# Attention with mixture of experts: a 32-row band per head, and paired products for the row maximum

## The edit

- Queries and keys are stored in device memory as one band of 32 rows per head: three rows per channel (24), a mask row, two rows for the maximum, zeros. A tile of queries holds four heads' bands; a head's keys lie in their own band, the other 96 rows are zero.
- The product for the maximum uses the first 25 rows of one head's band; two heads go into the two banks of one PSUM tile, and one reduction takes both. A step of it is one block of 128 queries of four heads. There are two such tiles (four banks).
- The transposed product still uses 128 rows; three banks in rotation serve it, the turned maxima and the experts' first layer. They had four.
- The lead is 8 groups instead of 6. The value product comes one group late instead of two, between the third and fourth transposed product. The values with their ones have two buffers.
- The front takes a batch's moments one batch ahead, the epsilon moves into the square root's bias, and the normalised rows are written where they stay. GpSimd fills constant rows in device memory by four DMAs and writes the mask row of each batch. Loads of four heads take 5 DMAs instead of 11.
- At the end, the attention's output is added in one step instead of two, and the last two batches are combined in another order.

```diff
-LEAD = 6
+LEAD = 8
+QUAD = 4
+STRIP = P // QUAD
+ROW_MASK = 3 * DH
+NR_MAX, NR_EXP = ROW_MASK + 1, ROW_MASK + 3
...
-        bA = [ps(f"bA{n}") for n in range(4)]
-        bD = [ps(f"bD{n}") for n in range(3)]
+        bX = [ps(f"bX{n}") for n in range(3)]
+        bD = [ps(f"bD{n}", (P, 2, 512)) for n in range(2)]
         bPV = ps("bPV")
...
             def load_quad(b, u, q):
+                h0 = u * UH + QUAD * q
+                sp.dma_start(Q[u][:, q, :].bitcast(F32), q_rows[b, h0:h0 + QUAD].rearrange("h r t -> (h r) t")
+                             ).then_inc(s_load[u][q], 16)
+                for h in range(QUAD):
+                    sp.dma_start(K[u][STRIP * h:STRIP * (h + 1), QUAD * q + h, :].bitcast(F32), k_rows[b, h0 + h]
                                  ).then_inc(s_load[u][q], 16)
...
             def scores_max(s):
-                q, head = (s // 4) % 2, s % 4
-                for k in range(TT):
+                q, k = (s // TT) % 2, s % TT
+                for pair in range(2):
                     take()
-                    nc.vector.tensor_reduce(nmax[q][:, k, head:head + 1], bank()[:], AX.X, ALU.max, negate=True
+                    nc.vector.tensor_reduce(nmax[q][:, k, 2 * pair:2 * pair + 2], bank()[:], AX.X, ALU.max, negate=True
                                             ).then_inc(s_dd, 1)
...
-                nc.vector.memset(var[q][:], 0.0)
-                dve.wait_ge(s_chain, b * F + 2)
-                nc.vector.tensor_scalar(var[q][:], mv[q][:, :, 1], EPS, None, ALU.add).then_inc(s_var, 1)
...
             def free():
-                wait(pe, s_dd, d.value(-2))
-                return bD[d.since % 3]
+                wait(pe, s_dd, d.value(-1))
+                return bD[d.value() % 2]
...
+            def next_x():
+                wait(pe, s_xd, x.value(-2))
+                return bX[x.value() % 3]
...
-            def scores_for_max(b, u, s, first, n):
-                for k in range(first, first + n):
-                    done(nc.tensor.matmul(free()[:], Q[u][:, s // 2, k * P:(k + 1) * P], K[u][:, s, :], start=True, stop=True))
+            def scores_for_max(b, u, s, pair):
+                q, k = s // TT, s % TT
+                to = free()
+                for n in range(2):
+                    h = 2 * pair + n
+                    rows_used = slice(STRIP * h, STRIP * h + NR_MAX)
+                    last = nc.tensor.matmul(to[:, n, :], Q[u][rows_used, q, k * P:(k + 1) * P], K[u][rows_used, QUAD * q + h, :],
+                                            start=True, stop=True)
+                done(last)
...
+            def scores(b, g, h):
+                filled(nc.tensor.matmul(next_x()[:], K[u][:, QUAD * q + h, j * P:(j + 1) * P], Q[u][:, q, :],
+                                        start=True, stop=True))
...
             def group(b, g, last=False, first=False):
-                ahead(0, 2)
-                if g >= 2:
-                    with_v(b, g - 2)
-                if new_maxima:
-                    maxima(b * HALVES + g // 4 + 1, (g // 4 + 1) % 2, b * GB + g)
-                ahead(2, 1)
-                scores(b, g, 0, 2, new_maxima, last)
-                ahead(3, 1)
-                scores(b, g, 2, 2, new_maxima, last)
+                if g % 4 == 1 and not (last and g // 4 == 3):
+                    maxima(b * HALVES + g // 4 + 1, (g // 4 + 1) % 2)
+                scores(b, g, 0)
+                ahead(0)
+                scores(b, g, 1)
+                ahead(1)
+                scores(b, g, 2)
+                if g > 0:
+                    with_v(b, g - 1)
...
+                scores(b, g, 3)
```

More of the change, by code:

```diff
@@ L60 @@
 COMBINED_BY_POOL = 2
[L61 to L67, removed]
+N_CONST, N_LATER = 8, 3
+WR_DMAS, LOAD_DMAS, MAX_DMAS = 4, 5, 4
+ZERO_DMAS, ROW_DMAS = 10, 4
+D_FIRST = (LEAD + 4) * 2
+D_TURN = GB * 2 + 4
 D_EXPERTS = 2 * 2 * NCH
-assert D_TURN % 3 == 0 and D_EXPERTS % 3 == 0
+assert D_FIRST % 2 == 0 and D_TURN % 2 == 0 and D_EXPERTS % 2 == 0
 D_EXPERTS_FROM = D_FIRST + EXPERTS_FROM * D_TURN + D_TURN
@@ L83, in value, with x_filled, maxima_taken @@
         return self.count + k
+def x_filled(b, g):
+    n = b * GB + g
+    experts_before = sum(n > (turn + 1) * GB + 3 for turn in range(EXPERTS_FROM, EXPERTS_TO))
+    return 1 + 4 * (n + 1) + (n + 3) // 4 + 2 * HC * NCH * experts_before
+def maxima_taken(m):
+    return x_filled(0, 4 * (m - 1)) + 1 if m else 1
 BETWEEN = [("rows", 0), ("rows", 1), ("results", 0), ("rows", 2), ("results", 1), ("results", 2)]
@@ L123, in build @@
         K = [sb(f"K{u}", [P, UH, T], F32R) for u in range(UNITS)]
-        Q = [sb(f"Q{u}", [P, UH // 2, T], F32R) for u in range(UNITS)]
-        zeros4 = sb("zeros4", [4, 2, T], F32R)
+        Q = [sb(f"Q{u}", [P, 2, T], F32R) for u in range(UNITS)]
         probs = sb("probs", [P, 8, T])
-        v_aug = sb("v_aug", [P, TT, H, 32])
+        v_aug = [sb(f"v_aug{q}", [P, TT, H, 32]) for q in range(2)]
         nmax = [sb(f"nmax{q}", [P, TT, 4]) for q in range(2)]
@@ L148, in build @@
                  for w in range(2) for q in range(2)}
-        xst = [xe[:, TT * q:TT * (q + 1), :] for q in range(2)]
         xT = [ye[:, TT * q:TT * (q + 1), :].rearrange("p n c -> p (n c)") for q in range(2)]
-        tail = probs[0:5, 0:2, :]
+        row_ones, row_zeros = probs[:, 0, :], probs[:, 1, :]
         scan, rank = (wfc[q][:].rearrange("p (n e) -> p n e", e=E) for q in range(2))
@@ L158, in build @@
         mv = [sb(f"mv{q}", [P, TT, 2]) for q in range(2)]
-        var = [sb(f"var{q}", [P, TT]) for q in range(2)]
+        eps = sb("eps", [P, 1])
         std = [sb(f"std{q}", [P, TT]) for q in range(2)]
@@ L185, in build @@
         s_fill = sem("s_fill")
+        s_padded = sem("s_padded")
+        s_ones = sem("s_ones")
         s_rows = sem("s_rows")
-        s_xin = [sem("s_xin0"), sem("s_xin1")]
+        s_xin = [sem(f"s_xin{b}") for b in range(B)]
         s_var = sem("s_var")
+        s_eps = sem("s_eps")
         s_std = sem("s_std")
@@ L200, in build @@
         s_mask = sem("s_mask")
-        s_wr = [sem("s_wr0"), sem("s_wr1")]
+        s_wm = [sem("s_wm0"), sem("s_wm1")]
+        s_wr = [sem(f"s_wr{b}") for b in range(B)]
         s_prefix = sem("s_prefix")
@@ L275, in _, with load_x @@
         def _(sp):
[L276 to L279 removed]
+            def load_x(b):
+                sp.dma_start(rows(acc, b), rows(x_v, b)).then_inc(s_xin[b], 16)
+            load_x(0)
             sp.dma_start(ident[:], ident_d).then_inc(s_ident, 16)
[L281 removed]
+            load_x(1)
             for t, src in ((wq_s, wq), (bq_s, bq), (wk_s, wk), (bk_s, bk)):
@@ L287, in _ @@
             sp.dma_start(bo_s[:], bo.to_broadcast([P, C])).then_inc(s_const, 16)
-            sp.dma_start(tail, tail_d).then_inc(s_later, 16)
+            for b in range(2, B):
+                load_x(b)
             for t, src in ((prefix, prefix_d), (keys, keys_d), (wo_s, wo)):
@@ L349, in _ @@
-            write_stacks(B - 1, 1)
-            for q in range(2):
-                load_quad(0, 1, q)
+                for w, stack in ((0, q_rows), (1, k_rows)):
+                    three = stack[b, :, 0:ROW_MASK, :].rearrange("h (c r) t -> h c (r t)", r=3)
+                    sp.dma_start(three[:, :, 0:2 * T], parts[w, q].rearrange("p s t -> p (s t)")).then_inc(s_wr[b], 16)
+                    sp.dma_start(three[:, :, 2 * T:3 * T], parts[w, q][:, HI[w], :]).then_inc(s_wr[b], 16)
+            def load_quad(b, u, q):
+                h0 = u * UH + QUAD * q
+                if u == 0 and q == 0:
+                    sp.wait_ge(s_wr[b], WR_DMAS * 16)
+                    sp.wait_ge(s_wm[b % 2], b // 2 * 16 + 16)
+                sp.dma_start(Q[u][:, q, :].bitcast(F32), q_rows[b, h0:h0 + QUAD].rearrange("h r t -> (h r) t")
+                             ).then_inc(s_load[u][q], 16)
+                for h in range(QUAD):
+                    sp.dma_start(K[u][STRIP * h:STRIP * (h + 1), QUAD * q + h, :].bitcast(F32), k_rows[b, h0 + h]
+                                 ).then_inc(s_load[u][q], 16)
@@ new lines, in max_rows @@
+            def max_rows(u, q, m):
+                sp.wait_ge(s_xd, maxima_taken(m))
+                for h in range(QUAD):
+                    at = STRIP * h + ROW_MAX
+                    sp.dma_start(Q[u][at:at + 2, q, :].bitcast(F32), nmT[q][2 * h:2 * h + 2, :].bitcast(F32)
+                                 ).then_inc(s_nq[q], 16)
+            for b in range(3):
+                write_stacks(b, b % 2)
+            sp.wait_ge(s_rows, ROW_DMAS * 16)
+            sp.wait_ge(s_padded, UNITS)
@@ L352, in _ @@
+            load_quad(0, 0, 0)
+            for b in range(3, 6):
+                write_stacks(b, b % 2)
+            load_quad(0, 0, 1)
+            for b in range(6, B):
+                write_stacks(b, b % 2)
+                load_quad(0, 1, b % 2)
+            for q in range(2):
                 max_rows(0, q, q)
-            for q in range(2):
-                sp.wait_ge(s_wr[q], B // 2 * WR_DMAS * 16)
```

(185 more changed lines are left out.)

195 lines of the change are left out of this document (71 added, 124 removed).

## The program it belongs to

```python
xn = layernorm(x)
# attention
scores = einsum('bthd,bshd->bhts', q, k) * 8 ** -0.5      # q, k, v: xn @ w.T + b
scores = where(xn[:, :, 0] != 0 (as key mask), scores, -inf)
attn = einsum('bhts,bshd->bthd', softmax(scores), v) @ wo.T + bo
# experts: 4096 tokens, top 2 of 8, rank within the expert < 1280
h = gelu(einsum('ecd,edh->ech', exp_batches, c_fc) + fc_bias)
exp_out = einsum('ech,ehd->ecd', h, c_proj) + proj_bias
out = x + attn + einsum('nec,ecd->nd', cb_weight, exp_out)
```

## Baseline

| what | value |
|---|---|
| time, median of 3 | 650.19 us |
| the profiled execution's own time | 655.98 us |
| its span in the trace | 654.2 us |
| TensorE busy (matmul) | 604.5 us, 92% |
| VectorE busy | 473.1 us, 72% |
| ScalarE busy | 396.6 us, 61% |
| GpSimd busy | 226.0 us, 35% |
| chain that ended last | PE 71%, DVE 13%, POOL 9%, issue 4% |
| mean granted clock of TensorE | 0.966 of full |

### Profiler output for the unedited kernel

The page is one execution under the profiler, slowest core; times in us unless marked ns, Lnnn a source line. Parts: engine busy times, 40 slices in busy tenths (PEclk is TensorE's granted clock), DMA queues, the critical chain, the costliest instruction groups (busy, mean ns, idle before and its releaser), DMA issues.

```text
span 654.2 us, 9955 instructions
## 1 busy us (share of the span) xinstructions
PE 604.5 (92%) x3474; PEld 380.5 (58%) x3474; DVE 473.1 (72%) x904; ACT 396.6 (61%) x781; POOL 226.0 (35%) x218
## 2 busy tenths in 40 slices
PE   2785999699999999999999999999999999999981
PEld 1442555355555557975569855589555797555521
DVE  6878989888898984159872289921788415988856
ACT  2762377367676778437774476764667843776770
POOL 9774511877773030000030000300002001777775
PEclk9997799799999999999999999999999999999995
DMA  3775236133322261112431121511225111442141
GB/s 87 258 249 196 99 146 204 34 88 112 98 85 66 72 148 42 41 41 71 116 73 47 50 72 53 148 41 41 70 74 148 42 41 49 122 105 68 50 130 48
DMA packets 59563, 60.91 MB, mean 93 GB/s; under 512 B 9541, under 2 KB 44357, under 8 KB 59514
## 3 DMA queue, kind: packets, MB, share of 16 engines
q1 hardware_dynamic: 53722, 46.49, 24.7%
q0 software_dynamic: 5792, 13.79, 6.9%
HBM read 33.87 MB, written 25.18 MB: 90 GB/s over the span
## 4 chain that ended last, share of the span: by engine, by line
PE 71%; DVE 13%; POOL 9%; issue 4%; DMA 1%; ACT 1%; POOLq 0%; DVEq 0%
PE bD L910 16%; PE bPV L947 15%; PE bA L934 13%; PE bD L1040 11%; POOL hid L520 5%; POOL xn_all L520 4%; DVE nmax L737 4%; PE bA L1028 3%; PE bA L1032 3%; PE bA L1029 3%; PE bD L956 2%; PE bA L918 2%; DVE xe L677 2%; PE bD L969 1%; DVE acc L808 1%
## 5 line engine op out<-in xcount | busy, mean ns | idle before, releaser
L737 DVE TENSOR_REDUCE nmax<-bD 128x1 f32<-128x512 f32 x512 | 338.9, 687 | 39.3 <-PE bD L910 38.2
L596 ACT ACTIVATE probs<-bA 128x512 f32<-128x512 f32 x512 | 263.9, 601 | 80.5 <-PE bA L934 79.9
L910 PE MATMUL bD<-K,Q 128*128 128x512 f32 x512 | 203.0, 440 | 3.7 <-DVE nmax L737 2.3
L934 PE MATMUL bA<-Q,K 128*128 128x512 f32 x512 | 160.4, 396 | 0.4 <-ACT probs L596 0.4
L910 PEld LDWEIGHTS bD<-K,Q 128*128 128x128 f32 x512 | 97.7, 193 | 104.5 <-DVE nmax L737 86.9
L947 PE MATMUL bPV<-probs,v_aug 128*32 128x512 f32 x1024 | 137.0, 607 | 0.5 <-ACT probs L596 0.5
L934 PEld LDWEIGHTS bA<-Q,K 128*128 128x128 f32 x512 | 96.5, 189 | 21.9 <-ACT probs L596 3.8
L510 POOL TENSOR_TENSOR wfc_hi<-wfc,ones 128x512 fp32r<-128x512 f32 x8 | 10.3, 1282 | 282.6 <-DMA pjb<-in_pjb 282.6
L1040 PE MATMUL bD<-wpj,hid 128*128 128x128 f32 x640 | 73.4, 275 | 0.0
L1040 PEld LDWEIGHTS bD<-wpj,hid 128*128 128x128 f32 x640 | 72.4, 192 | 0.0
L787 DVE TENSOR_TENSOR ye<-bD,pjb 128x512 f32<-128x512 f32 (+1 forms) x24 | 14.5, 603 | 79.6 <-PE bD L1040 79.6
(11 more groups left out here) (105 smaller groups left out, 475.5 us busy)
## 6 DMA issues: line engine op xcount, KB each, us to landing
slot_x<-hid POOLq DMA_DIRECT2D x10, 512.0 KB, 3.5
xe<-slot_x SPq DMA_DIRECT2D x8, 640.0 KB, 4.6
slot_y<-ye SPq DMA_DIRECT2D x8, 640.0 KB, 3.7
q_parts<-hid SPq DMA_DIRECT2D x8, 512.0 KB
k_parts<-hid SPq DMA_DIRECT2D x8, 512.0 KB
Q<-q_parts SPq DMA_DIRECT2D x32, 128.0 KB
K<-k_parts SPq DMA_DIRECT2D x64, 64.0 KB
Q<-q_parts SPq DMA_DIRECT2D x64, 64.0 KB
```

What stands on the lines that cost most here:

```text
L596: nc.scalar.activation(probs[:, (g % 2) * 4 + h, :], bA[h][:], ACT.Exp, scale=SCALE).then_inc(s_exp, 1)
L737: nc.vector.tensor_reduce(nmax[q][:, k, head:head + 1], bank()[:], AX.X, ALU.max, negate=True).then_inc(s_dd, 1)
L910: done(nc.tensor.matmul(free()[:], Q[u][:, s // 2, k * P:(k + 1) * P], K[u][:, s, :], start=True, stop=True))
L934: nc.tensor.matmul(bA[h][:], K[u][:, 4 * q + h, j * P:(j + 1) * P], Q[u][:, 2 * q + h // 2, :], start=True, stop=True).then_inc(s_st, 1)
```

## Measured

New time over old: 1.1118, so slower.

The changed kernel takes 725.79 us (median of 10 runs) against 653.03 us for the kernel before in the same runs: ratio 1.1118, 95% interval 1.1089 to 1.1148. It is 11% slower. The profiled execution has a span of 727.1 us, 72.9 more than the 654.2 of before. Five of the 15 executions of the changed kernel took 735 to 742 us at a lower mean clock of TensorE (0.943 to 0.950 against 0.958 to 0.965), and some of the experiments' did likewise; medians and ratios are without them.

The account below looks back on a forecast made before the run. TensorE was taken to bound attention, with VectorE close behind. 100 groups at 0.24 gave 24 us, the front about 3.5, the reordered end perhaps 2; 650 - 30 gave 620 us, range 596 to 672.

Parts of the forecast that it names:

- the two pairs at 0.46 us: Attention group: the four products for the maximum as two overlapping row-band pairs, 0.46 us instead of 0.92.
- the group at 2.8: One attention group on TensorE: 0.99 + 0.92 + 0.46 + 0.20 + 0.24 = 2.8 us, from 3.04.
- the four new changes at 0.06 each: Attention group: array shape changes six times instead of twice; each new change put at 0.06 us, by judgement.
- The slower case in the prediction: Attention: each new shape change costs 0.20, group 3.37 us, 100 groups add 33, about 677 us; chance of slower 0.29.
- Row bands overlap: TensorE, products for the maximum: row bands assumed to overlap as the four column strips do, 0.46 us instead of 0.92.
- The reduction over 1024 columns: VectorE, attention group: two reductions over 1024 columns need about 2.4 us, so VectorE no longer holds the pairs back.
- The front was to gain 3.5 us: Front, before attention: the variance step goes, 0.44 us a batch, about 3.5 us in all.
- the 100 groups ahead of the last expert's store: Attention: only about 100 of 128 groups count, as gathers behind that store run to 637.5; 100 x 0.24 = 24 us.
- The reordered combination: End of the kernel: combining in another order gives perhaps 2 us.

## Afterwards

### Why the prediction was wrong

**Main cause.** The kernel went from 653.0 to 725.8 us, and the largest single cause lies in attention's groups. The change puts the four products for the row maximum on row bands of the array, in two pairs, each framed by full-array work. That adds four changes of the array's shape to every group, and each change between full array and row bands costs 0.20 us. A group went from 3.04 to 3.39 us, some 44 us over 128 groups. With the products for the maximum alone put back on the full array, everything else as changed, the group took 3.06 us and the kernel 695.0, so 31 of the 73 us came back. In the traces attention took 34.6 us less, although a wait of 6.7 us of another kind falls into that run, and the end behind the last value product took 4.0 more. With the bands kept but both pairs of a group side by side, which makes four changes of shape instead of six, the two groups read took 2.76 and 2.96 and the kernel 687.3. The banks were shared out alike in all three kernels, so fewer banks do not explain the difference. The other 42 us have other causes (below).

**The step that failed.** The prediction took the two pairs at 0.46 us in a group instead of 0.92 for four products, and the group at 2.8 instead of 3.04. It read 0.20 us as the price of going back from the value product's column strips to the full array, and then took the four new changes at 0.06 each, by judgement, since short bands have little to load. No row stood behind the 0.06. They cost 0.20 each, also with 25 rows to load, in both directions: 0.43 for a transposed product of 0.23, and 0.43 for a pair of 0.23. So a group gained 0.46 on the pairs and paid 0.80 for the changes. The Trainium skill, TensorEngine Tiling (Array Packing), Key Properties, says that changing the tiling mode, and not just the tile, drains the engine; the traces agree, since four bands in a row paid the 0.20 once. The slower case in the prediction, 3.37 us a group, was met within 0.02; it deserved the larger chance. Its time of 677 us still fell 49 short, because the sum left out what follows below.

**What held.** Row bands overlap: two products of 512 columns took 0.43, change included, and four of them 0.43 when they stood together. The reduction over 1024 columns takes 1.22 us, two of them 2.44, as forecast. But VectorE did not set the pace, so its gain became idle time behind TensorE, 102 us instead of 38.

**What the sum left out.** Three terms.

- The front was to gain 3.5 us and lost 25.1 up to the first value product. Queries and keys are stored with three rows per channel instead of two, and with constant rows: 33.55 MB written to device memory instead of 25.18. SyncE issues four stores of them a batch instead of two. With the third rows and constant rows of seven batches left out (7.1 MB and 14 stores), the first value product came 12.4 us earlier and the kernel took 714.5 us. With the constant rows (3.4 MB) only moved behind the front, the first transposed product came 3.7 us earlier. Whether it is the bytes or the number of stores stays open. The rest is not taken apart by a run; the trace shows a slow first normalisation (9.2 us against 3.3 for four steps) and a first group at the lower clock of 1.2 GHz (8.2 us to its value product against 4.3).
- The expert stages were to stay as they were. They take 38.9 us instead of 34.8, 16.5 us in all, and did so in every run, also with the products on the full array. The trace shows 3.57 us of new waits in a stage, for VectorE or ScalarE to empty banks of which there are fewer. No run put the banks back there, so this rests on the idle rows.
- Only the 100 groups ahead of the last expert's store were to count, as the gathers behind it end last. This nearly held: from the end of the last expert stage to the end of the kernel 109.1 us passed instead of 106.9. Attention itself now ended last, 7.7 us slower there, but the end behind it, which no longer waits for the gathers, became 5.4 us shorter. The reordered combination was to give 2 us; no run tried it alone. From the last value product to the end, where it lies, 14.8 us were left of 20.2, but 18.8 with the products back on the full array, so most of the 5.4 is not its doing.

### What to carry to other kernels

Count the changes of TensorE's array shape in the inner loop before packing small products: at 0.20 us each, two bands that save 0.23 do not pay for the 0.40 of being framed by full-array work, but four in a row save 0.69 for the same 0.40. When an order is rearranged to save changes, check the loop through the banks, too: with three changes instead of four the kernel was slower, 700.9 against 687.3, because three banks made TensorE wait for ScalarE. A layout that makes loads simpler can make stores larger, and in a front where the DMA engines are busy at 0.8 to 0.9 that can be time.

### What the runs showed of the hardware

A conversion of 16 columns on VectorE, 0.18 us as a rule, can take until a GpSimd operation that started before it ends. Timeline of the kernel with the late constant rows:

```profile
126.43 8.60 DVE L749 CAST nmhl<-nmax 128x16 fp32r<-128x16 f32 x1
...
126.13 8.86 POOL L493 TENSOR_TENSOR acc<-acc,bo_s 128x4096 f32<-128x4096 f32 x1 [2.42 <-DMA slot_x<-hid]
```

Both end at 135.0. The same pair held VectorE for 5.87 us in the kernel before, for 6.7 and 6.5 us with the products on the full array and with the pairs side by side, and for 1.78 us with both pairs behind the third transposed product, each time until GpSimd's end. In the changed kernel, and with the third and constant rows left out, no conversion falls into GpSimd's 8.9 us; reductions do, and keep their 1.22 us. The Trainium skill, SBUF — State Buffer, SBUF: two separate sides, describes a port pair that VectorE or GpSimd, whichever starts first, holds for a whole instruction; the traces agree. So up to 8.6 us of such a kernel come or go with where one operation happens to fall, and a comparison of single runs has to look for it. The first normalisation of the changed kernel, 9.2 us, runs beside GpSimd's clearing of the key tiles (9.84 to 16.8), which fits but was not tried by itself.
